# A Gram tile's four quarters copied out of PSUM by one engine instead of two

**Profile.** How to read it: one execution, slowest core, us unless ns; L and a number is a source line. 1 busy time by engine, 2 the same in 40 slices (tenths; PEclk the granted TensorE clock), 3 DMA queues, 4 the chain that set the end, 5 groups by cost and what they waited for, 6 DMA issues and landing times.

```text
span 402.7 us, 13904 instructions
## 1 busy us (share of the span) xinstructions
PE 340.2 (84%) x6271; PEld 316.3 (79%) x6271; DVE 250.8 (62%) x265; ACT 193.6 (48%) x302; POOL 266.3 (66%) x278
## 2 busy tenths in 40 slices
PE   0967284987999999989999989988999999977566
PEld 0856274977999899988988888988989898867565
DVE  3895373677866785678658776677657875633211
ACT  4466145273445464464636444555527364556222
POOL 5789777777777777777777777777777777300000
PEclk9999587898999999999999999999999999999968
DMA  8992135222122322232132212231222222110110
GB/s 210 239 220 66 42 112 152 55 70 65 54 75 64 76 55 63 73 80 55 54 82 67 69 54 72 64 82 55 61 78 71 63 55 80 43 21 4 23 20 1
DMA packets 21719, 29.65 MB, mean 74 GB/s; under 512 B 6753, under 2 KB 15487, under 8 KB 21661
## 3 DMA queue, kind: packets, MB, share of 16 engines
q0 software_dynamic: 8544, 17.36, 16.0%
q1 hardware_dynamic: 11737, 9.53, 10.0%
q10 hardware_dynamic: 1379, 1.88, 1.5%
HBM read 25.60 MB, written 0.01 MB: 64 GB/s over the span
## 4 chain that ended last, share of the span: by engine, by line
PE 68%; POOL 16%; issue 7%; ACT 4%; DVE 3%; DMA 1%; ACTq 1%
PE ps_t L387 15%; PE ps_t L388 14%; POOL rows L337 12%; PE ps_g L423 11%; PE ps_g L442 10%; PE ps_g L472 6%; PE ps_t L400 6%; POOL tab_lo L344 2%; PE ps_g L482 2%; POOL h L337 2%; DVE onehot L776 2%; PE ps_id L362 2%; PE ps_t L455 1%; ACT vec L589 1%; ACT vec L594 1%
## 5 line engine op out<-in xcount | busy, mean ns | idle before, releaser
L337 POOL DMA_INDIRECT rows<-in_tbl,ids_all x256 | 246.8, 964 | 79.6 <-issue 75.7
L776 DVE TENSOR_TENSOR onehot<-ps_id,entry_f 125x1024 fp32r<-125x1024 f32 x152 | 179.3, 1219 | 61.4 <-PE ps_t L388 39.2
L387 PE MATMUL ps_t<-onehot,tab_hi 125*128 125x256 f32 x608 | 162.0, 300 | 15.5 <-DVE onehot L776 11.1
L388 PE MATMUL ps_t<-onehot,tab_lo 125*128 125x256 f32 x608 | 155.8, 289 | 0.0
L387 PEld LDWEIGHTS ps_t<-onehot,tab_hi 125*128 125x128 f32 x608 | 120.1, 198 | 20.7 <-issue 10.2
L388 PEld LDWEIGHTS ps_t<-onehot,tab_lo 125*128 125x128 f32 x608 | 120.5, 198 | 1.6
L579 ACT COPY vec<-ps_t 128x512 f32<-128x512 f32 (+1 forms) x84 | 81.1, 1018 | 46.3 <-PE ps_t L400 44.6
L423 PE MATMUL ps_g<-vec 128*26 128x26 f32 x4096 | 53.0, 192 | 8.5 <-issue 4.4
L423 PEld LDWEIGHTS ps_g<-vec 128*26 128x26 f32 x4096 | 43.9, 104 | 19.5 <-issue 10.5
L400 PE MATMUL ps_t<-ident,rows 128*128 128x128 f32 x256 | 41.5, 285 | 16.4 <-DMA rows<-in_tbl,ids_all 15.4
L260 ACT COPY gram<-ps_g 26x832 f32<-26x832 f32 x32 | 27.0, 843 | 58.1 <-PE ps_g L423 57.9
(11 more groups left out here) (69 smaller groups left out, 294.5 us busy)
## 6 DMA issues: line engine op xcount, KB each, us to landing
rows<-in_tbl,ids_all POOLq DMA_INDIRECT x256
gram<-in_tbl SPq DMA_DIRECT2D x6, 448.0 KB
vec<-in_tbl SPq DMA_DIRECT2D x4, 448.0 KB
wraw<-in_W_top ACTq DMA_DIRECT2D x7, 256.0 KB
zh_lo<-gram SPq DMA_DIRECT2D x32, 36.0 KB
rows_d<-in_r_dense_features SPq DMA_DIRECT2D x32, 32.0 KB
zh_lo<-gram SPq DMA_DIRECT2D x16, 31.5 KB
zh_lo<-gram SPq DMA_DIRECT2D x15, 28.0 KB
```

Of the source, the lines that this page charges most:

```text
L337: pool.indirect_dma_start(out=row_buffer(n, k)[:, slot, :], out_offset=None, in_=tables[f], in_offset=bass.IndirectOffsetOnAxis(ap=ids_all ...
L387: nc.tensor.matmul(o, tab_hi[0:PK, x, b, :], onehot[0:PK, part, k, :], start=(b == 0), stop=False)
L388: last = nc.tensor.matmul(o, tab_lo[0:PK, x, b, :], onehot[0:PK, part, k, :], start=False, stop=(b == NK - 1))
L776: last = nc.vector.tensor_tensor(onehot[0:PK, part], ps_id[0:PK, x % 2:x % 2 + 1, :].broadcast_to((PK, HK, SB)), entry_f[0:PK, part * HK:( ...
```

**Old kernel.**

| what | before |
|---|---|
| time, median of 3 | 406.11 us (406.05 to 406.36) |
| the profiled execution: its time, its span | 404.68 us, 402.7 us |
| TensorE (PE) busy | 340.2 us, 84% |
| VectorE (DVE) busy | 250.8 us, 62% |
| ScalarE (ACT) busy | 193.6 us, 48% |
| GpSimd (POOL) busy | 266.3 us, 66% |
| L260 on ACT: 32 copies of a quarter | 27.0 us, mean 843 ns |
| L260 on DVE: 32 copies of a quarter | 32.8 us, mean 1024 ns |

**Reference program.**

```python
e = jnp.stack([tbl_0[ids[:, 0]], tbl_1[ids[:, 1]], ..., tbl_25[ids[:, 25]]], axis=1)   # 2048 x 26 x 128
sd = jnp.einsum('bfd,bd->bf', e, dense)
ss = jnp.einsum('bfd,bgd->bfg', e, e)
pairs = ss[:, iu, ju]                                  # upper triangle, 325 values a sample
h = jnp.concatenate([dense, sd, pairs, dense], axis=1)
h = jnp.maximum(h @ W_top1 + b_top1, 0.0)              # 607 x 512
h = jnp.maximum(h @ W_top2 + b_top2, 0.0)              # 512 x 256
y = h @ W_top3                                         # 256 x 1
```

**Modification.** ScalarE copies all four quarters of a Gram tile, one after the other, at the place in its order where it copied two. VectorE copies none, and its `gram_out` is gone. The semaphore `s_gdve`, on which SyncE, GpSimd, TensorE and ScalarE also waited, is gone; `s_gact` now stands for the whole tile.

```diff
@@ TensorE: gram_products @@
                         pe.wait_ge(s_gact, n - TS + 1)
-                        pe.wait_ge(s_gdve, n - TS + 1)
@@ TensorE: layer_one @@
                     pe.wait_ge(s_gact, TS * (i + 1) + 1)
-                    pe.wait_ge(s_gdve, TS * (i + 1) + 1)
@@ ScalarE @@
-                copy_gram(nc.scalar.copy, n, (0, 1), s_gact)
+                copy_gram(nc.scalar.copy, n, range(Q), s_gact)
@@ VectorE @@
-            def gram_out(n):
-                dve.wait_ge(s_gram, n + 1)
-                if n == 0:
-                    dve.wait_ge(s_lopool, NX - NX0)
-                if n >= TS:
-                    for c in range(NZ):
-                        dve.wait_ge(s_z[c], n // TS * ZMOVED[c])
-                copy_gram(nc.vector.tensor_copy, n, (2, 3), s_gdve)
-
@@
                     make_onehot(i, 7)
-                    gram_out(TS * i - 1)
                     make_onehot(i, 8)
@@
                 make_onehot(i + 1, 2)
-                gram_out(TS * i)
                 make_onehot(i + 1, 3)
@@
-            gram_out(NT - 1)
             split_z(NS - 1)
```

More of the change, by code:

```diff
@@ L198, in build @@
         s_gact = sem("s_gact")
-        s_gdve = sem("s_gdve")
         s_z = [sem(f"s_z{c}") for c in range(NZ)]
@@ L297, in _ @@
                 sp.wait_ge(s_gact, TS * i + 1)
-                sp.wait_ge(s_gdve, TS * i + 1)
                 if i >= 1:
@@ L305, in _ @@
                     sp.wait_ge(s_gact, TS * i + 2)
-                    sp.wait_ge(s_gdve, TS * i + 2)
                     move_pairs(TS * i + 1, (1, 2))
@@ L313, in _ @@
             sp.wait_ge(s_gact, NT)
-            sp.wait_ge(s_gdve, NT)
             for b in BY_SP:
@@ L348, in _ @@
             pool.wait_ge(s_gact, NT)
-            pool.wait_ge(s_gdve, NT)
             for b in BY_POOL:
@@ L744, in _ @@
             gram_out(NT - 1)
-            act.wait_ge(s_gdve, NT)
             act.wait_ge(s_gact, NT)
```

**Effect.** Run time went up by 4.8%.

| | before | after |
|---|---|---|
| median | 406.24 us (406.05 to 408.15, 4 runs) | 426.27 us (423.72 to 428.19, 4 runs) |
| the profiled execution: its time, its span | 404.68, 402.7 us | 423.72, 421.9 us |

The ratio is 1.0478, with a 95% interval of 1.0409 to 1.0548: the change costs 20.0 us, where 14.9 were forecast. The profiled execution of after is its fastest; its slowest took 4.5 us more, and their mean granted clocks were 0.950 and 0.939.

What follows compares the result with a forecast made beforehand. TensorE was taken to bound the steady steps; 6.6 us (first halves), 7.7 (second halves) and 1.3 (last tile) make 15.6, taken as about 15 for one-hot waits won back: 421.0 us, range 412.5 to 426, slower 0.92.

Steps and rivals of the forecast that it cites:

- What sets the pace: Steady steps: TensorE, busy 42.47 of 45 us, bounds the kernel; GpSimd's 32 gathers of a step need about 40 us.
- The first halves: ScalarE's looked-up pair copy, and TensorE's next lookup with it, starts 1.1 us later; six steps, 6.6 us.
- The second halves: Layer one, right behind the even tile's copies, starts later; seven steps counted at 1.1 us each, 7.7 us.
- The last tile: Its Gram copies are on the final chain and take 3.4 instead of 2.06 us: 1.3 us.
- VectorE's free time: Shorter TensorE waits for one-hots may win part back, 15.6 to about 15 us; strongest case for the other side 404.5 us.
- The step that failed: TensorE's granted clock was taken as 1.00 in the steady steps; the sum has no term for it.
- Durations of one copy: Each of 16 Gram tiles: ScalarE gets 1.70 us more, VectorE loses 2.06; a tile is out after 3.4 us.

**Why the kernel became slower, and where the prediction was short.**

**The main cause.** TensorE sets the pace, and at two places in each step the next thing it does waits for a copy that now stands in ScalarE's queue. With four copies in a row instead of two on each of two engines, a Gram tile is out 3.4 us after its products instead of 2.06, and all that stands behind it in ScalarE's order moves back by up to 1.7 us. In the second half of a step layer one waits for the copies of the even tile: these waits grew from 2.6 to 9.5 us. In the first half TensorE waits for the copy of a looked-up pair, which stands behind the copies of the odd tile: these waits grew from 4.2 to 7.9 us, and 3.0 us for the dense transposes are new. The two places about add up. With only the even tiles on ScalarE the kernel took 6.2 us more; with only the odd ones, 10.7; the whole change costs 20.0, and the difference of 3.1 us would fall to the last tile, for which the traces have 2.0. With VectorE copying the even tiles alone the kernel took 19.4 us more with less work on ScalarE, so at the even tile it is its late end and not ScalarE's load that costs. With extra copies by ScalarE behind its part of the odd tiles, and every tile on time, the waits for the pair copies were 7.9 us, as after the change: in the first half it is the place in ScalarE's order. That kernel's time shows it less surely than its waits: 8.2 us more by the median, with four runs from 408.56 to 418.66 us against 405.96 for the kernel before.

**What sets the pace** was forecast as TensorE, at nearly full busy share in the steady steps. It held: TensorE's busy time is 343.8 us after and 340.2 before, the span grew by 19.2 us, and the growth is its waits and its clock. The waits for gathered rows, which would have hidden a loss, are in the first 100 us.

**The first halves** were forecast at 1.1 us in six of them, 6.6 us, for the pair copy that starts later. The mechanism held and this part of the sum nearly: the pair copy started 0.95 to 1.27 us later, 6.9 us in all. The forecast took the idle time ahead of it, 0.60 us, from one half; four of the six had only 0.31 to 0.37. In the trace the steps from an odd tile to the next even one grew by 1.01 to 1.53 us in five of the six, and by 2.66 in the one where the clock fell: 8.8 us in all. The wait was split in two, up to 0.45 us at the dense transposes and 0.61 more at the lookup, which the forecast had as one. A seventh such half, ahead of 103 us, was not counted; the dense transposes waited 1.16 us in it, but it grew by only 0.15, and the trace of the kernel before has a fall of the clock there (0.56 from 93 to 96 us) that the one of after has not. The Trainium skill, "Perfetto Trace Analysis", section "Optimizing Scalar/DVE Operations", says that moving work to ScalarE may make sense when VectorE is saturated; VectorE was busy for 62% here and stood idle longer after the change, so the condition was not met.

**The second halves** were forecast at 1.1 us in seven steps, 7.7 us, for layer one that starts later. They grew by 8.0, but that this is so near is partly luck, for the sum hides two errors: six of the seven grew by 0.23 to 1.17 us, 4.3 in all where 6.6 were meant, and the last by 3.7, since TensorE stood 2.93 us instead of 1.62 and then ran most of 24 products at the lower clock. The waits themselves grew by 6.9 us. In the middle steps part of that is made up by Gram products that stalled less: from 100 us on those in runs of about 64 took 29.5 us in all, 30.6 before.

**The last tile** was forecast at 1.3 us. ScalarE issued the pairs 3.44 us behind the start of the copies instead of 2.09, which is 1.35; the stretch to the end grew by 2.0. The other 0.7 us lie in layer one of the last step, whose products took 7.97 us in the chain and 7.25 before. The clock was at its lower level until 410.45 us, 4.5 us into these products; before the change it was so for their first 2.9 us. That is an estimated 0.8 us.

**VectorE's free time** was expected to win back about 0.6 us (15.6 were rounded down to 15). The waits for one-hots fell from 11.1 to 9.1 us, but in the first 100 us, where TensorE then waited longer for the gathered rows (17.3 us, 15.4 before); up to 103 us nothing was won. With two quarters left out altogether, and so VectorE free and ScalarE not loaded, the kernel took 5.1 us less, at most 1.8 of it because the tiles were out sooner and at most 0.6 from one-hots; the rest stays open.

**The step that failed** is a term that the sum put at nothing without a reason: granted clock. The forecast took it as 1.00 throughout, as it was in the steady steps before. The forecast of about 15 us compares with 19.0 between the profiled executions. 3.2 of these are two falls of the clock, at 318 and 380 us, and another 0.7 the longer stretch at the lower level in the tail; the kernel before had one fall with TensorE busy, at 93 us, that after had not, whose cost by its length was about as much as that of one of these, so the balance of the clock is an estimated 2 to 2.5 us rather than 4. The credit for VectorE's time, which did not come, is 0.6 more. The median is 426.27 us, 5.3 above the forecast and 0.3 above the stated range; the ratio of 1.0478 on the 406.11 us that the forecast started from would be 425.5. Where the last 1.0 us between the profiled execution and the median comes from is open: the four runs of after have clocks of 0.950, 0.943, 0.939 and 0.935 for 423.72, 425.13, 428.19 and 427.42 us, which points to the clock, but only the first has a trace, and in the kernel before time and mean clock did not go together (403.04 us at 0.951, 410.01 at 0.953).

**Durations of one copy** held: ScalarE 843 ns before and 845 after, VectorE 1024. The Trainium skill, "VectorE: DVE Perf Modes", section "The TRN2 errata", gives 172 cycles at 1.2 GHz for ScalarE and 120 at 0.96 for VectorE, plus one for each element, an estimate of 837 and 992 ns for these 832 elements; the traces agree within 4%.

**What to carry to other kernels.**

Sharing a copy out of PSUM between two engines is worth the time by which the whole is out sooner, and not the load that it takes off either; look for the instruction on the pacing engine that starts right behind it. Before work is added in front of a copy, read the idle time ahead of each later copy in that engine's order, and in every step: here it was 0.3 to 0.6 us for 1.7 us of work. And where TensorE runs at full clock with short waits, price a longer wait with a possible fall of the clock behind it.

**What the hardware showed that was not expected.**

Waits of 1.2 us were at times followed by the lower clock, and at times not: in the kernel with the odd tiles on ScalarE, six lookups waited 1.22 us each between 134 and 363 us, and the clock fell behind two of them; after the change it fell behind one of the same six; in the kernel with extra copies the same six waits of 1.21 us went without a fall in the profiled run. Nor does the length alone decide at layer one's last wait: the clock fell in it or right behind it in the four kernels where it took 2.93, 2.99, 3.70 and 5.19 us; of the other four it did not fall at 1.62, 1.63 and 1.68 us, but it did at 1.22, in the kernel with two quarters left out. A fall in the steady steps cost 1.3 to 1.7 us. The four runs of the kernel with extra copies differ by 10 us (408.56 to 418.66); whether that is such falls was not traced.

64 Gram products, which have 26 columns each and their own weight load, took 0.66 us at best, about 0.8 in the middle case and up to 2.36, with no semaphore named ("issue"). What holds them was not tried; it moves a half step by up to 1 us either way, and comes and goes with small shifts in time.
